# Routing weights spread over the partitions by a DMA through DRAM, and the output banks lent to five expert products

**Trace summary.** The page is one execution under the profiler, slowest core; times in us unless marked ns, Lnnn a source line. Parts: engine busy times, 40 slices in busy tenths (PEclk is TensorE's granted clock), DMA queues, the critical chain, the costliest instruction groups (busy, mean ns, idle before and its releaser), DMA issues.

```text
span 1272.2 us, 23965 instructions
## 1 busy us (share of the span) xinstructions
PE 1189.9 (94%) x8443; PEld 765.8 (60%) x8443; DVE 757.8 (60%) x2031; ACT 385.8 (30%) x943; POOL 112.1 (9%) x231
## 2 busy tenths in 40 slices
PE   4888998989999999889999999999999999999987
PEld 3566565656666656556666666666666666656543
DVE  5557646665655665665765655655556566566443
ACT  4333223233323223332332323322233222332111
POOL 2110011110001110110111110001100111000000
PEclk9989999999999989999999999999999999999997
DMA  7510111011111101111111101111011100110000
GB/s 192 166 35 2 51 43 43 26 52 49 41 49 49 43 15 49 49 43 48 49 49 49 49 8 49 41 49 49 8 49 41 49 28 29 49 41 33 33 33 35
DMA packets 42114, 59.52 MB, mean 47 GB/s; under 512 B 3680, under 2 KB 16480, under 8 KB 42080
## 3 DMA queue, kind: packets, MB, share of 16 engines
q1 hardware_dynamic: 42080, 59.05, 14.2%
HBM read 42.26 MB, written 16.78 MB: 46 GB/s over the span
## 4 chain that ended last, share of the span: by engine, by line
PE 87%; DVE 8%; issue 3%; ACT 1%; POOL 1%; DMA 0%; DVEq 0%; POOLq 0%; ACTq 0%
PE ps_qkv L1048 15%; PE ps_qkv L1049 15%; PE ps_qkv L1050 15%; PE ps_out L1115 9%; PE ps_wide L1115 7%; PE ps_tall L1000 5%; PE ps_front L981 3%; PE ps_tall L970 2%; DVE qkv L675 2%; PE ps_wide L1095 2%; PE ps_attn L1080 1%; PE ps_attn L1059 1%; PE ps_tall L1048 1%; PE ps_tall L1049 1%; PE ps_tall L1050 1%
## 5 line engine op out<-in xcount | busy, mean ns | idle before, releaser
L675 DVE SCALAR_TENSOR_TENSOR qkv<-ps_qkv,mask_share,qkv 128x384 f32<-128x384 f32 x384 | 236.6, 616 | 294.9 <-PE ps_qkv L1051 282.8
L1048 PE MATMUL ps_qkv<-w_hi,pool_hl 128*128 128x384 f16 x1184 | 389.9, 329 | 16.0 <-DVE qkv L675 9.9
L1049 PE MATMUL ps_qkv<-w_lo,pool_hl 128*128 128x384 f16 x1184 | 390.0, 329 | 0.0
L1050 PE MATMUL ps_qkv<-w_hi,pool_hl 128*128 128x384 f16 x1184 | 389.5, 329 | 0.0
L1048 PEld LDWEIGHTS ps_qkv<-w_hi,pool_hl 128*128 128x128 f16 x1184 | 116.8, 99 | 97.4 <-issue 27.3
L1050 PEld LDWEIGHTS ps_qkv<-w_hi,pool_hl 128*128 128x128 f16 x1184 | 116.8, 99 | 78.9 <-issue 3.4
L1049 PEld LDWEIGHTS ps_qkv<-w_lo,pool_hl 128*128 128x128 f16 x1184 | 116.5, 98 | 65.7 <-issue 2.2
L526 ACT ACTIVATE rexp<-gated 128x16 f32<-128x16 f32 x32 | 6.9, 216 | 357.2 <-DVE gated L840 357.2
L410 POOL TENSOR_TENSOR sq_half<-pool_sq 128x256 f32<-128x256 f32 x64 | 46.5, 726 | 727.1 <-ACT pool_sq L518 727.1
L522 ACT ACTIVATE ao_hi<-ao_e 128x1024 f16<-128x1024 f32 x64 | 67.2, 1050 | 104.5 <-DVE ao_e L742 104.5
L742 DVE TENSOR_TENSOR ao_e<-ps_wide,aoT 128x512 f32<-128x512 f32 x128 | 87.3, 682 | 4.5 <-PE ps_wide L1095 4.5
(11 more groups left out here) (182 smaller groups left out, 1843.6 us busy)
## 6 DMA issues: line engine op xcount, KB each, us to landing
x_sb<-in_x_dram SPq DMA_DIRECT2D x32, 512.0 KB, 3.7
xo_sb<-in_x_dram SPq DMA_DIRECT2D x32, 512.0 KB, 4.3
out_dram<-xo_sb SPq DMA_DIRECT2D x64, 256.0 KB, 2.0
w_raw<-in_L_ffn_q_proj_dram SPq DMA_DIRECT2D x8, 256.0 KB, 4.4
w_raw<-in_L_ffn_k_proj_dram SPq DMA_DIRECT2D x8, 256.0 KB, 4.6
w_raw<-in_L_ffn_v_proj_dram SPq DMA_DIRECT2D x8, 256.0 KB, 5.3
wo_raw<-in_L_ffn_o_proj_dram SPq DMA_DIRECT2D x8, 256.0 KB, 5.7
W_raw<-in_L_cond_W_dram SPq DMA_DIRECT2D x1, 256.0 KB, 3.7
```

Source lines behind the costliest of these rows:

```text
L675: dve.scalar_tensor_tensor(out=qkv[:, Q.slot, t, :], in0=product_banks[i], scalar=mask_share[:, Q.slot, t, e:e + 1], in1=qkv[:, Q.slot, t, :],
L1048: pe.matmul(psum, hi[:, c, :], w_hi[:, e, c, :], start=(c == 0), stop=False)
L1049: pe.matmul(psum, hi[:, c, :], w_lo[:, e, c, :], start=False, stop=False)
L1050: pe.matmul(psum, lo[:, c, :], w_hi[:, e, c, :], start=False, stop=(c == NC - 1))
```

**Old kernel.**

| what | value |
|---|---|
| median of 3 runs | 1270.88 us (1268.3 to 1271.45) |
| the profiled execution, own time | 1274.02 us |
| its span | 1272.2 us |
| PE busy | 1189.9 us, 94% |
| DVE busy | 757.8 us, 60% |
| ACT busy | 385.8 us, 30% |
| mean granted TensorE clock | 0.982 |
| PE in the chain that ended last | 87% |
| DMA over the span | 59.52 MB, 47 GB/s |

**Reference program.**

```python
xn, sn = x / max(norm(x), EPS), sim / max(norm(sim), EPS)
logits = xn @ sn - sigmoid(gates)
gated = relu(logits); mask = gated > 0          # the two best where none is positive
routing_weights = softmax(where(mask > 0, gated, NEG))
q = einsum('tc,ecd,te->td', x, q_proj, mask)    # k and v likewise
attn_out = softmax(causal(q @ k.T / sqrt(D))) @ v
final = einsum('td,edc,te->tc', attn_out, o_proj, mask * routing_weights)
out = x_in + final                              # x above is the pooled x_in
```

**Modification.** The routing weights of a pair are transposed once, in fp32, to 16 rows of 128 tokens. ScalarE copies the rows out, SyncE stores them to DRAM (8 KB) and loads them back with the source broadcast to all 128 partitions (8 KB each, 1 MB in all) into `wide_weight`. `widen_weights` and its selectors are gone. VectorE multiplies a whole sequence (128x1024) in one instruction from SBUF, twice a pair instead of four times. The bank of `ps_wide` becomes a second `ps_out`; products 2, 3, 6, 7 and 14 of stage Q go to the two `ps_out` banks, and `had_bank` says which product had a bank before. Output products of stage O wait for `taken[6]` and `taken[7]` of the pair in stage Q, products 3 and 14 for `y_ready`. The removed memsets and selectors of GpSimd, and the declarations, are left out below.

```diff
...
         inv2 = sb("inv2", [P, 2])
         inv_w2 = sb("inv_w2", [P, 2])
-        weight = sb("weight", [P, 2, E])
-        weight16 = sb("weight16", [P, 2, P], fp16)
-        weightT = sb("weightT", [P, 2, S], fp16)
+        weight = sb("weight", [P, P])
+        weightT = sb("weightT", [2 * E, S])
+        weight_rows = nc.dram_tensor("weight_rows", [2 * E, S], fp32, kind="Internal").ap()
+        wide_weight = sb("wide_weight", [P, 2, E, S])
         aoT = sb("aoT", [P, 2, S])
         ao_e = sb("ao_e", [P, 2, E, S])
...
         ps_attn = pb("ps_attn", [P, 512])
         ps_qkv = [pb(f"ps_qkv{i}", [P, 512]) for i in range(2)]
-        ps_out = pb("ps_out", [P, C])
-        ps_wide = pb("ps_wide", [P, HE, S])
+        ps_out = [pb(f"ps_out{t}", [P, C]) for t in range(2)]
+
         tall = [p[:].rearrange("p c s -> p (c s)")[:, 0:D3] for p in ps_tall]
         narrow = [p[:, 0:D3] for p in ps_qkv]
-        product_banks = narrow * 5 + tall + narrow * 2
-        had_bank = [14, 15] + list(range(8)) + [None, None, 8, 9, 12, 13]
+        wide_open = [p[:, 0:D3] for p in ps_out]
+        product_banks = (narrow + wide_open) * 2 + narrow + tall + [narrow[1], narrow[0], wide_open[0], narrow[1]]
+
+        had_bank = [13, 15, 14, None] + list(range(6)) + [None, None, 9, 8, None, 12]
...
                     after(sp, y_stored[A_.slot], 32 * A_.turn)
                     sp.dma_start(xo_sb[:, A_.slot, :, :], rows(x, A_)).then_inc(xo_in[A_.slot], 16)
+                if A_ is not None:
+                    done, stored = kept(A_.done), kept(16 * A_.done)
+                    sp.wait_ge(weightT_copied, done)
+                    sp.dma_start(weight_rows, weightT[:]).then_inc(rows_stored, 16)
+                    sp.wait_ge(rows_stored, stored)
+                    sp.dma_start(wide_weight[:].rearrange("p t e s -> p (t e s)"),
+                                 weight_rows.rearrange("(o r) s -> o (r s)", o=1).broadcast_to([P, 2 * E * S]))\
+                      .then_inc(wide_in, 16)
                 if O is not None:
                     for t in range(2):
...
             def copy_ao(A_):
-                after(act, ao_e_ready[3], A_.before)
+                after(act, ao_e_ready[1], A_.before)
                 act.wait_ge(ao_ready, A_.done)
+                act.activation(weightT[:], ps_attn[0:2 * E, 2 * S:3 * S], ACT.Copy).then_inc(weightT_copied, 1)
                 act.activation(aoT[:].rearrange("p t s -> p (t s)"), ps_attn[:, 0:2 * S], ACT.Copy)\
                    .then_inc(ao_copied, 1)
-                act.activation(weightT[:].rearrange("p t s -> p (t s)"), ps_attn[:, 2 * S:4 * S], ACT.Copy)\
-                   .then_inc(weightT_copied, 1)
             def pooled_high(F, t):
...
             def weighted_high(O, t):
-                act.wait_ge(ao_e_ready[2 * t + 1], O.done)
+                after(act, out_ready[t], O.before)
+                act.wait_ge(ao_e_ready[t], O.done)
                 act.activation(ao_hi[:, t, :, :], ao_e[:, t, :, :], ACT.Copy).then_inc(ao_hi_ready[t], 1)
...
                 if is_first(A_):
-                    dve.wait_ge(selectors_ready, 1)
+                    dve.wait_ge(weights_zeroed, 1)
                 steps = Steps(weighed, A_)
                 dve.wait_ge(exp2_done, A_.done)
                 steps.mark(dve.reciprocal(inv2[:], sum2[:]))
                 steps.wait()
                 steps.mark(dve.tensor_tensor(out=inv_w2[:], in0=inv2[:], in1=inv_w[:, A_.slot, :], op=ALU.mult))
                 steps.wait()
-                dve.scalar_tensor_tensor(out=weight[:], in0=wexp[:, A_.slot, :, :], scalar=SA,
-                                         in1=wide(inv_w2[:], E), op0=ALU.mult, op1=ALU.mult)
-                steps.mark(dve.scalar_tensor_tensor(out=weight16[:, :, 0:E], in0=wexp[:, A_.slot, :, :], scalar=SA,
-                                                    in1=wide(inv_w2[:], E), op0=ALU.mult, op1=ALU.mult))
-                steps.wait()
-                dve.tensor_tensor(out=weight16[:, :, E:2 * E], in0=weight[:], in1=weight16[:, :, 0:E],
-                                  op=ALU.subtract).then_inc(weight_ready, 1)
+                dve.scalar_tensor_tensor(out=weight[:, 0:2 * E].rearrange("p (t e) -> p t e", t=2),
+                                         in0=wexp[:, A_.slot, :, :], scalar=SA, in1=wide(inv_w2[:], E),
+                                         op0=ALU.mult, op1=ALU.mult).then_inc(weight_ready, 1)
                 assert steps.count == WEIGHT_STEPS
-            def weigh(O, t, h):
-                if t == 0 and h == 0:
+            def weigh(O, t):
+                if t == 0:
                     dve.wait_ge(ao_copied, O.done)
-                dve.wait_ge(wide_ready[2 * t + h], O.done)
-                dve.tensor_tensor(out=ao_e[:, t, h * HE:(h + 1) * HE, :], in0=ps_wide[:],
-                                  in1=aoT[:, t:t + 1, :].broadcast_to([P, HE, S]), op=ALU.mult)\
-                   .then_inc(ao_e_ready[2 * t + h], 1)
+                    dve.wait_ge(wide_in, 16 * O.done)
+                dve.tensor_tensor(out=ao_e[:, t, :, :], in0=wide_weight[:, t, :, :],
+                                  in1=aoT[:, t:t + 1, :].broadcast_to([P, E, S]), op=ALU.mult)\
+                   .then_inc(ao_e_ready[t], 1)
             def weighted_low(O, t):
...
                     dve.wait_ge(xo_in[O.slot], 16 * O.turn + 16)
                 dve.wait_ge(out_ready[t], O.done)
-                psum = ps_out[:] if t == 0 else ps_wide[:].rearrange("p e s -> p (e s)")
-                dve.scalar_tensor_tensor(out=xo_sb[:, O.slot, t, :], in0=psum, scalar=1.0 / (SA * SW),
+                dve.scalar_tensor_tensor(out=xo_sb[:, O.slot, t, :], in0=ps_out[t][:], scalar=1.0 / (SA * SW),
                                          in1=xo_sb[:, O.slot, t, :], op0=ALU.mult, op1=ALU.add)\
                    .then_inc(y_ready[t], 1)
...
                             r(router)
+                run(weigh, O, 0)
                 run(x_low, F)
                 if is_first(F):
                     kinds_of_all()
                     squares_of_columns()
                 if is_first(Q):
                     weight_low(3)
-                run(weigh, O, 0, 0)
                 run(take_expert, Q, 0, 1)
+                run(weigh, O, 1)
                 run(max_attention, A_)
                 if is_first(Q):
                     weight_low(4)
-                run(weigh, O, 0, 1)
                 run(take_expert, Q, 0, 2)
                 if is_first(Q):
...
                     weight_low(0)
                     sums_of_columns()
-                run(weigh, O, 1, 0)
                 run(attention_weights, A_)
                 run(take_expert, Q, 0, 4)
                 if is_first(Q):
                     weight_low(6)
                 run(weighted_low, O, 0)
                 run(take_expert, Q, 0, 5)
-                run(weigh, O, 1, 1)
                 run(take_expert, Q, 0, 6)
                 if is_first(Q):
...
                     last = pe.matmul(ps_attn[:, 0:E], ones[:], sim_sq[:, c, :], start=(c == 0), stop=(c == NC - 1))
                 last.then_inc(sim_ss_ready, 1)
-                for i in range(2):
-                    pe.matmul(ps_qkv[i][:, 0:D3], zeros16[:, 0:P], zeros16[:], start=True, stop=True)
+                for bank in narrow + wide_open:
+                    pe.matmul(bank, zeros16[:, 0:P], zeros16[:], start=True, stop=True)
             def transpose_x(F):
...
                 return pe.snap(bits_of[Q.slot])
-            def qkv_expert(Q, F, i, bits):
+            def qkv_expert(Q, F, O, i, bits):
                 t, e = divmod(i, E)
                 if is_first(Q) and t == 0:
                     pe.wait_ge(w_split, e + 1)
-                if i < 2:
+                if i < 3:
                     after(pe, taken[had_bank[i]], Q.before)
+                elif i == 3:
+                    if O is not None:
+                        after(pe, y_ready[1], O.before)
+                elif i == 14:
+                    if O is not None:
+                        pe.wait_ge(y_ready[0], O.done)
+                    else:
+                        pe.wait_ge(taken[6], Q.done)
                 elif had_bank[i] is not None:
                     pe.wait_ge(taken[had_bank[i]], Q.done)
...
                 pe.wait_ge(weight_ready, A_.done)
                 pe.wait_ge(p2T_copied, A_.done)
-                for t in range(2):
-                    pe.matmul(ps_attn[:, t * S:(t + 1) * S], qkv[:, A_.slot, t, 2 * D:D3], p2T[:, t, :],
-                              start=True, stop=True)
-                    last = pe.matmul(ps_attn[:, (2 + t) * S:(3 + t) * S], weight16[:, t, :], ident16[:], start=True,
-                                     stop=True)
+                pe.transpose(ps_attn[:, 2 * S:3 * S], weight[:], ident[:])
+                for t in range(2):
+                    last = pe.matmul(ps_attn[:, t * S:(t + 1) * S], qkv[:, A_.slot, t, 2 * D:D3], p2T[:, t, :],
```

(49 more changed lines are left out.)

**Effect.** New time over old: 0.9658, so faster.

| | median | range | ratio to before (95% interval) |
|---|---|---|---|
| before, same chip | 1269.59 us | 1268.24 to 1271.45 | |
| changed | 1226.37 us | 1222.48 to 1229.73 | 0.9658 (0.9625 to 0.969) |

The kernel became 3.4% faster, 43 us.

What follows compares the result with a forecast made beforehand. The prediction took TensorE to bound the kernel. Gains of 28 + 13 + 8 + 1 = 50 us, less 3 us given back, led to 1224 us, 8 times in 10 between 1208 and 1241.

Steps and rivals of the forecast that it cites:

- The first term: In TensorE's stream: removed spreading matmuls 28 us, their waits for VectorE 13 us, two small transposes joined into one perhaps 1 us.
- five expert products in the two output banks: Expert products waiting for banks VectorE holds, 17.6 us: four banks in turn instead of two save about half, 8 us.
- given back in router and last pair: 3 us lost: VectorE's router steps no longer hidden behind removed TensorE work, and a longer handover in the last pair.
- TensorE bounds the kernel, so its work and its waits come off the end: TensorE, busy 94% of the span and 87% of the chain of waits: what leaves it or its waits shortens the kernel.
- PE waits for VectorE's product with the weights, 13.0 us: Profile row for the widening matmuls' waits for VectorE, counted as 13 us gained when those matmuls go.
- What a removed matmul is worth: Each widening group of four matmuls on TensorE costs its 0.22 us shift of the next matmul; 128 groups make 28 us.
- VectorE gets no more work: VectorE's products with the weights: one 128x1024 operation from SBUF takes 1216 ns, replacing two of 682 ns from PSUM.
- The transfer: Store and broadcast load of the weights through DRAM: about 10 us by estimate, hidden within over 12 us available.
- The prediction's slot of 40 us: Time per pair, 1272.2 / 32 = 40 us; weights ready in its middle and needed at the head of the next.
- the strongest way to a slower kernel: Slow broadcast copies miss the next slot's head and hold VectorE; 3 us a pair, 96 us; slower had chance 0.07.

**Why the total was right and its parts were not.**

The changed kernel was predicted at 1224 us and measured at 1226.37 us. The direction and the total held; the split into terms did not. The first term was 21 us too large and the others were together 17 us too small, so it is luck that a gain of 47 us was predicted and one of 43 us came.

| step of the sum | predicted | measured |
|---|---|---|
| matmuls that spread the weights, their waits, one transpose less | 28 + 13 + 1 = 42 us | 21 us |
| VectorE's two whole products early in the slot in place of four pieces between its takes | 0 us | 11 us with two banks, 7 us with four |
| five expert products in the two output banks | 8 us | 11 us (16 us with VectorE's old order) |
| given back in router and last pair | -3 us | inside the above |

Read down, with the transfer first, then VectorE's order, then the banks: 21 + 11 + 11 = 43 us, which is the measured gain. Each of the last two terms is a difference of two ratios and, by an estimate from their intervals, good to about 6 us.

**"TensorE bounds the kernel, so its work and its waits come off the end."** The prediction took 28 us for the spreading matmuls, 13 us for their waits and 1 us for a transpose. Only half of it came. With the transfer in place, but banks and VectorE's order as before, the kernel took 1252.71 us against 1272.56, 21 us less (ratio 0.9836, interval 0.9801 to 0.9871). In that run's profile PE's busy time fell by 27.0 us (1189.9 to 1162.9), close to what the groups' spacing says. But PE's time without work did not fall by the 13 us of the removed waits: it rose by 7.6 us, from 82.3 to 89.9. PE's waits for a bank that VectorE held rose from 17.6 to 29.6 us. The same was seen with nothing in the place of the matmuls: the kernel before, less its widening, took 1259.38 us, only 13 us less, with 32.5 us of waits for a bank. This is the step that failed. The row "PE waits for VectorE's product with the weights, 13.0 us" does not say that the wait is a price of the widening. VectorE did the same operations in the same order; when TensorE no longer waited for one of them, it waited at the next.

**What a removed matmul is worth.** The prediction priced a group of four matmuls by its start to the next start, 0.22 us, and not by the 0.39 us of its busy time. This was right for TensorE's stream, and an upper bound for the kernel. Putting 120 such groups into the changed kernel cost 17 us by ratios and 24.8 us by the profiled spans; spacing says 26, busy time 47. The Trainium skill, page "TensorE: Matmul & The Clock Gate", section "Back-to-back issue gap", gives N / 2.4 + 2.5 ns for an isolated gap, 56 ns at 128 columns; four make an estimate of 0.22 us, and the trace agrees. The same section of the Trainium skill has about 81 ns for a sustained stream of weight loads and matmuls, an estimate of 0.32 us for four; the trace does not agree, and the measurement decides.

**"VectorE gets no more work."** True (739.5 us busy after, 757.8 before), and it hid the point. The change moved VectorE's work. Two pieces of 0.68 us stood between its takes of products 3 to 6, where TensorE needs the banks back; both whole products (1.22 us each) now stand ahead of product 2's take, one of them at the head of the slot. The prediction put this at nothing. With the same TensorE stream and the same two banks, the new places and the whole products took the kernel from 1252.71 to 1241.97 us, the waits for a bank from 29.6 to 24.9 us, and the wait for the pooling weights, which ScalarE copies behind VectorE's product, from 3.4 to 0.5 us. How much is due to the places and how much to half as many instructions (740.6 in place of 749.0 us of VectorE) was not tried apart.

**The banks.** The prediction took 8 us for them, about half of the 17.6 us that TensorE waited for a bank. In fact no such wait is left in the changed kernel: from 24.9 us to zero, once the transfer and the order are in. They bring 11 us and not 25 because TensorE now runs into what lies behind: the wait for the router's mask grew from 6.9 to 15.8 us and those for the two exponentials from 4.2 to 13.0 us. The prediction put this giving back at 3 us. An attempt to win the exponentials' part by putting the attention's maximum ahead of a 1.2 us product brought nothing (ratio 0.9685 against 0.9658): one exponential's wait fell by 2.0 us, the other's rose by 5.5 us.

**The transfer.** The prediction held that the store and the load would be hidden, and they were. The broadcast of 8 KB to 128 partitions, 1 MB, landed 4.7 us after its issue, the store ahead of it in 1.4 us, and VectorE was idle for 0.1 us before all 64 products that read it. From landing to first use at least 12 us passed in 30 of the 32 pairs, 10 us in the last but one and 4 us in the last. The prediction's slot of 40 us was too long, as the 32 loads are issued 36 us apart (the first at 84.6 us, the last at 1196.3 us); nothing hung on it. A load that comes too late, the strongest way to a slower kernel (about 1317 us), did not come. The Trainium skill, page "DMA: Bandwidth & Descriptors", section "Anatomy of one DMA — SWDGE (gpsimd) path", fits transfers issued by GpSimd with 2.0 us + bytes / 436 GB/s; for 1 MB that is an estimate of 4.4 us. This load, which SyncE issued, came close to it with 4.7 us; the store of 8 KB took 1.4 us, less than the 2.0 us.

The main cause of the 43 us is that the spreading matmuls left TensorE's stream and that TensorE no longer waits for VectorE to give banks back (17.6 us before, none after). With the transfer alone the kernel gained 21 us; the other 22 us of the 43 came from VectorE's two early, whole products (11 us) and from the two further banks (11 us). In the profiles TensorE's busy time fell from 1189.9 to 1147.5 us, 27.0 of these 42.4 us with the transfer alone; the other 15.4 us fell with the same matmuls in the stream, while waits went away and the granted clock rose from 0.975 to 0.982, which were not separated. What is left open: how the last 7 us between no widening at all and the transfer with everything else old divide (1259.38 and 1252.71 us, intervals that overlap), and the banks with the real widening, which were not tried because the widening needs one of the banks.

**What to carry to other kernels.**

A wait that stands beside removed work is not gained with it: ask where the same two engines meet next, and whether the follower's order of work or the number of buffers moves that meeting too. Price a matmul by start to next start, and a change in the sum by undoing its parts one at a time, since a right total can hide two wrong terms. An operation that is off the critical path is best put where no other engine waits behind it, also by way of a third one: here TensorE waited up to 3.1 us for a copy of ScalarE that stood behind a product of VectorE.

**What the runs showed of the hardware.**

A wait can cost more than its length, through the granted clock. PE and clock from 190 to 215 us, about the same part of the work in each (columns: us, PE, PEld, DVE, ACT, POOL busy, granted clock, DMA share, GB/s). First the kernel before:

```profile
190.00:215.00 25.00, 19.98 (x153) 12.68 (x152) 17.51 (x47) 8.92 (x24) 3.03 (x5) 1.00 0.09 32
```

The changed kernel with the banks and VectorE's order of before:

```profile
190.00:215.00 25.00, 19.51 (x114) 11.97 (x115) 16.50 (x43) 7.47 (x20) 3.08 (x5) 0.86 0.14 54
```

With the new order and two banks:

```profile
190.00:215.00 25.00, 21.79 (x142) 12.76 (x141) 18.31 (x53) 7.95 (x21) 3.23 (x6) 0.93 0.15 55
```

With the old order and four banks:

```profile
190.00:215.00 25.00, 20.99 (x127) 12.63 (x126) 16.08 (x51) 6.00 (x16) 3.26 (x6) 0.86 0.15 54
```

And the changed kernel:

```profile
190.00:215.00 25.00, 24.14 (x176) 15.34 (x175) 18.42 (x50) 8.01 (x19) 3.30 (x6) 1.00 0.32 107
```

The kernel before waited several times in this stretch, 0.75, 0.48, 0.68 and 1.43 us among them, and kept the full clock. With waits of 1.75, 0.78 and 1.49 us, and shorter ones, TensorE was granted 0.86 of full speed (part of the stretch at 1.2 GHz, the rest at 2.4), with one of 1.62 us and shorter ones 0.93, and with one of 3.12 us 0.86. In the two stretches at 0.86 the sixteen matmuls of the pooling, which follow the last of these waits, took 3.78 and 3.79 us; in the kernel before and in the changed one they took 2.05 us. The busy time of the stretch alone does not tell the clock: 19.98 us went with 1.00, and 21.79 us with 0.93. Each row is one execution, so this is no rule. Over the whole program the clock does not favour the changed kernel: 0.982 in the profiled execution of both, and between 0.972 and 0.985 in those of the kernel before beside the experiments.

Also new to me: a 128x1024 fp32 product from SBUF took 1217 ns beside two of 682 ns for its halves from PSUM, and halves from SBUF took 681 ns each (the runs with VectorE's old order), so the 9 us less of VectorE time come from issuing half as many instructions and not from the memory.
